# A hybrid attention and state-space kernel: norm roots on VectorE, paired projections and contexts, filler products

### What does this kernel compute?

```python
qkv = layernorm(x) @ w_qkv.T + b_qkv           # 16 heads of 8 channels
zn = z / max(norm(z), 1e-12)                   # z is q or k, by head
proj = einsum('bhtd,rhdm->rbhtm', zn, omega)   # 2 nodes x 32 features
prf = exp(clip(proj * sqrt_2s - s, -20, 20)) / sqrt(M)
feat = proj ** 2 / sqrt(M) * prf * sqrt(weight)
# causal over tokens, written as a scan in the reference:
ctx = (mask * (feat_k @ feat_q.T)).T @ [v, 1]; out = ctx / denominator
x1 = x + out @ w_out.T + b_out
```

### What does the change do?

The root of the q and k norms was a logarithm and an exponential on ScalarE and a Newton step on GpSimd; now it is an integer estimate and three Newton steps on VectorE. The first normalisation moves from ScalarE to VectorE, with fewer steps on GpSimd before it. The bias is folded into w_qkv before the rounding of the FFN weights instead of within it. All clips of sequence 0 move from VectorE to GpSimd. The buffers of features go from 2 to 4 (the features now overwrite the squares), those of the scores from 3 to 4. Pairs are numbered so that two neighbours lie in different groups of 32 rows: their projections take 32 rows each instead of 128 with zeros, and omega shrinks from 512 KB to 128 KB. The contexts of two pairs (four heads, each in its own 32 columns) are issued together. TensorE gets products of the identity that nobody reads: one before the first step, six after the q, k and v products, one after the first transposes of q and k. The orders of all five lists are also changed, in the mixer and the last FFNs by small moves that are left out here.

```diff
+ROOT_SEED, ROOT_STEPS = 1597463007.0, 3
...
-SLOT_BUFFERS = 2
-S_BUFFERS = 3
+SLOT_BUFFERS = 4
+S_BUFFERS = 4
...
-    return (4 * (pair // 2) + pair % 2, 4 * (pair // 2) + pair % 2 + 2)
+    first = 8 * (pair // 4) + 4 * (pair % 2) + pair // 2 % 2
+    return (first, first + 2)
+def rows_of(pair):
+    first = 32 * (2 * (pair // 4) + pair % 2)
+    return slice(first, first + 32)
...
-        omega = sb("omega", [P, PAIRS, P])
+        omega = sb("omega", [P, 2, P])
...
-        feat = sb("feat", [P, SLOT_BUFFERS, 2 * SEQ])
+        feat = sqf
...
             def deviation_a(b):
-                deviation(norm_a, b)
+                pool.wait_ge(norm_a.var.sem, norm_a.var.at(b, 1))
+                rstd = norm_a.rstd[:, b, 0]
+                pool.tensor_scalar(rstd, norm_a.mean_var[:, b, :, 1], LN_EPS, 1.0, ALU.add,
+                                   ALU.mult).then_inc(a_var_plus_eps.sem, 1)
+                pool.wait_ge(a_var_plus_eps.sem, a_var_plus_eps.at(b, 1))
+                pool.tensor_tensor(rstd, rstd, minus_half[:, 0:TILES], ALU.pow
+                                   ).then_inc(norm_a.dev.sem, 1)
...
-            def newton_step(b):
-                r, t = rnorm[:, b], newton_t[:, b]
-                pool.wait_ge(rnorm_rough.sem, rnorm_rough.at(b, 1))
-                pool.tensor_tensor(t, r, r, ALU.mult).then_inc(newton.sem, 1)
-                pool.wait_ge(newton.sem, newton.at(b, 1))
-                pool.tensor_tensor(t, t, sumsq_qk[:, b], ALU.mult).then_inc(newton.sem, 1)
-                pool.wait_ge(newton.sem, newton.at(b, 2))
-                pool.tensor_scalar(t, t, -0.5, 1.5, ALU.mult, ALU.add).then_inc(newton.sem, 1)
-                pool.wait_ge(newton.sem, newton.at(b, 3))
-                pool.tensor_tensor(r, r, t, ALU.mult).then_inc(rnorm_done.sem, 1)
...
             deviation_a(0)
+            constants_of_features()
             deviation_a(1)
-            constants_of_features()
+            clip(0, 0)
+            clip(0, 1)
+            clip(0, 2)
+            clip(0, 3)
+            clip(0, 4)
             residual_plus_bias(0)
+            clip(0, 5)
+            clip(0, 6)
             residual_plus_bias(1)
-            newton_step(0)
-            newton_step(1)
+            clip(0, 7)
             clip(1, 0)
...
-            def log_norm(b):
-                act.wait_ge(sumsq_max.sem, sumsq_max.at(b, 1))
-                act.activation(rnorm[:, b], sumsq_qk[:, b], ACT.Ln).then_inc(norm_log.sem, 1)
-            def root_norm(b):
-                act.wait_ge(norm_log.sem, norm_log.at(b, 1))
-                act.activation(rnorm[:, b], rnorm[:, b], ACT.Exp, scale=-0.5).then_inc(
-                    rnorm_rough.sem, 1)
...
-                    act.wait_ge(feat_done.sem, n + 1 - SLOT_BUFFERS)
+                    act.wait_ge(s_ps.sem, n + 1 - SLOT_BUFFERS)
...
-            normalise_a(0)
-            normalise_a(1)
             copy_xnt(0)
             copy_xnt(1)
             copy_qk(0)
+            square_qk(0)
+            copy_qk(1)
+            square_qk(1)
             copy_v(0)
-            square_qk(0)
+            copy_znt(0)
             copy_v(1)
-            copy_qk(1)
-            log_norm(0)
-            root_norm(0)
-            square_qk(1)
-            exp_a_log()
-            log_norm(1)
-            root_norm(1)
-            copy_znt(0)
             features_in(0, 0)
             features_in(0, 1)
+            features_in(0, 2)
+            features_in(0, 3)
             copy_znt(1)
             cross(0, 0)
-            features_in(0, 2)
-            features_in(0, 3)
-            copy_ffn_weights()
             cross(0, 1)
...
+            def normalise_a(b):
+                dve.wait_ge(norm_a.dev.sem, norm_a.dev.at(b, 1))
+                for t in range(TILES):
+                    dve.tensor_scalar(xn_a[:, b, t], xa[:, b, t], norm_a.mean_var[:, b, t, 0:1],
+                                      norm_a.rstd[:, b, 0, t:t + 1], ALU.subtract, ALU.mult
+                                      ).then_inc(norm_a.normed.sem, 1)
...
+            def root_norm(b):
+                s, r, t = sumsq_qk[:, b], rnorm[:, b], newton_t[:, b]
+                dve.wait_ge(sumsq_max.sem, sumsq_max.at(b, 1))
+                dve.tensor_scalar(r.bitcast(I32), s.bitcast(I32), -0.5, ROOT_SEED, ALU.mult,
+                                  ALU.add).then_inc(root.sem, 1)
+                for n in range(ROOT_STEPS):
+                    dve.wait_ge(root.sem, root.at(b, 3 * n + 1))
+                    dve.scalar_tensor_tensor(t, r, -0.5, r, ALU.mult, ALU.mult
+                                             ).then_inc(root.sem, 1)
+                    dve.wait_ge(root.sem, root.at(b, 3 * n + 2))
+                    dve.tensor_tensor(t, t, s, ALU.mult).then_inc(root.sem, 1)
+                    dve.wait_ge(root.sem, root.at(b, 3 * n + 3))
+                    dve.scalar_tensor_tensor(r, t, 1.5, r, ALU.add, ALU.mult
+                                             ).then_inc(root.sem, 1)
             def scale_qk(b):
-                dve.wait_ge(rnorm_done.sem, rnorm_done.at(b, 1))
+                dve.wait_ge(root.sem, root.at(b, 1 + 3 * ROOT_STEPS))
...
-            def clip(b, j):
-                n = PAIRS * b + j
-                dve.wait_ge(exp_done.sem, n + 1)
-                if n:
-                    dve.wait_ge(clipped.sem, n)
-                dve.tensor_scalar(expf[:, n % SLOT_BUFFERS], expf[:, n % SLOT_BUFFERS], EXP_LOW,
-                                  EXP_HIGH, ALU.max, ALU.min).then_inc(clipped.sem, 1)
...
             clear_values()
             statistics_a(0)
+            normalise_a(0)
             statistics_a(1)
+            normalise_a(1)
+            fold_bias()
             round_weights(0)
             round_weights(1)
             round_weights(2)
-            fold_bias()
             round_weights(3)
+            sum_squares(0)
+            root_norm(0)
             round_weights(4)
+            scale_qk(0)
+            sum_squares(1)
+            root_norm(1)
             round_weights(5)
-            sum_squares(0)
+            scale_qk(1)
             round_weights(6)
-            round_weights(7)
-            sum_squares(1)
-            scale_qk(0)
-            round_weights(8)
-            scale_weights()
-            scale_qk(1)
-            clip(0, 0)
             features(0, 0)
-            clip(0, 1)
             features(0, 1)
             mask(0, 0)
-            clip(0, 2)
+            round_weights(7)
+            round_weights(8)
+            mask(0, 1)
             features(0, 2)
-            clip(0, 3)
-            mask(0, 1)
             features(0, 3)
-            clip(0, 4)
             mask(0, 2)
...
+            def keep_busy():
+                pe.wait_ge(built, 8)
+                pe.matmul(bank[:, PROJ_BANKS[0]].rearrange("p (k t) -> p k t", t=P), ident[:],
+                          ident[:].unsqueeze(1).broadcast_to([P, 4, P]), start=True, stop=True)
...
-            def project(b, j):
-                n = PAIRS * b + j
+            def project(b, q):
                 pe.wait_ge(znt_done.sem, znt_done.at(b, 1))
-                if n >= 2:
-                    pe.wait_ge(sq_done.sem, n - 1)
-                pe.matmul(bank[:, PROJ_BANKS[n % 2]], omega[:, j], znt[:, b], start=True, stop=True
-                          ).then_inc(proj_ps.sem, 1)
+                if b or q:
+                    pe.wait_ge(sq_done.sem, PAIRS * b + 2 * q)
+                else:
+                    pe.wait_ge(attention_loaded, 16 * ATTENTION_LOADS)
+                for j in (2 * q, 2 * q + 1):
+                    pe.matmul(bank[:, PROJ_BANKS[j % 2]], omega[rows_of(j), j // 2 % 2], znt[rows_of(j), b],
+                              start=True, stop=True).then_inc(proj_ps.sem, 1)
...
-            def context(b, j):
-                n = PAIRS * b + j
-                if j == 0:
+            def context(b, q):
+                if q == 0:
                     pe.wait_ge(v_done.sem, v_done.at(b, TILES))
                     if b:
                         pe.wait_ge(att_done.sem, att_done.at(b, 0))
-                pe.wait_ge(s_diag_done.sem, n + 1)
-                pe.wait_ge(s_cross_done.sem, n + 1)
+                pe.wait_ge(s_diag_done.sem, PAIRS * b + 2 * q + 2)
+                pe.wait_ge(s_cross_done.sem, PAIRS * b + 2 * q + 2)
                 for k in range(TILES):
-                    for h in range(2):
-                        head = heads_of(j)[h]
-                        side, quarter, below = head // 8, head % 8 // 2, head % 2
-                        first = CPITCH * head - CROWS * below
-                        columns = vext[:, b, k].rearrange(
-                            "p h e -> p (h e)")[:, first:first + CTILE]
-                        o = bank[CTILE * quarter:CTILE * (quarter + 1), CONTEXT_BANK,
-                                 SEQ * side + P * k:SEQ * (side + 1)]
-                        scored = s_sb[:, n % S_BUFFERS, h]
```

(220 more changed lines are left out.)

67 lines of the change are left out of this document (29 added, 38 removed).

### Where does the old version spend its time?

One profiled execution on the slowest core, in us unless ns is written; L12 is line 12 of the kernel. 1 busy time (PEld: TensorE's weight loads), 2 busy tenths in 40 slices (PEclk: granted clock), 3 DMA queues, 4 the chain that ended last, 5 costly groups with the idle time before them and its releaser, 6 DMA issues.

```text
span 220.2 us, 2207 instructions; the slowest of 8 cores (214.5 to 220.2 us)
## 1 busy us (share of the span) xinstructions
PE 147.2 (67%) x573; PEld 74.1 (34%) x573; DVE 162.8 (74%) x299; ACT 114.6 (52%) x245; POOL 76.4 (35%) x118
## 2 busy tenths in 40 slices
PE   2527089999997968716832859584877766564543
PEld 0113036454553635605420525111123221333342
DVE  6166546655387784328899999999999998689980
ACT  0605958756665522254696549596545840633310
POOL 3433220002224105160016788264664586020600
PEclk9999658999999997666975599969797999888895
DMA  3750000000000000000069900089700000000000
GB/s 88 199 105 19 0 0 0 3 3 0 0 3 1 0 0 3 0 0 0 6 112 226 412 16 3 6 144 299 316 5 0 0 0 0 0 0 1 0 24 24
DMA packets 7677, 11.10 MB, mean 50 GB/s; under 512 B 2537, under 2 KB 5490, under 8 KB 7666
## 3 DMA queue, kind: packets, MB, share of 16 engines
q1 hardware_dynamic: 7122, 10.71, 17.5%
q10 hardware_dynamic: 544, 0.26, 0.4%
HBM read 10.64 MB, written 0.33 MB: 50 GB/s over the span
## 4 chain that ended last, share of the span: by engine, by line
PE 31%; DVE 16%; POOL 15%; DMA 12%; issue 12%; ACT 9%; SPq 3%; POOLq 0%; ACTq 0%; DVEq 0%
POOL read L548 10%; DMA c_row<-b_and_c_rows 9%; PE bank L1564 7%; PE bank L1606 4%; PE bank L1717 4%; PE bank L1579 3%; PE bank L1532 2%; DMA b_row<-w_down_dram 2%; SPq L385 2%; PE bank L1673 2%; PE bank L1646 2%; DVE ffn_qh_scale L1155 1%; DVE ffn_h L1201 1%; DVE ffn_h L1163 1%; DVE ffn_rounded L1176 1%
## 5 line engine op out<-in xcount | busy, mean ns | idle before, releaser
L1717 PE MATMUL bank<-read,ident 128*128 128x512 f32 x64 | 39.8, 733 | 13.6 <-POOL read L548 12.9
L548 POOL TENSOR_TENSOR read<-state,c_row 128x512 f32<-128x512 f32 x32 | 40.0, 1267 | 23.0 <-DVE state L1291 18.3
L1291 DVE TENSOR_TENSOR_SCAN state<-bank,drive 128x512 f32<-128x512 f32 x32 | 38.1, 1214 | 1.8 <-ACT bank L850 0.7
L850 ACT ACTIVATE bank<-conv,neg_a 128x255 f32<-128x255 f32 x64 | 27.6, 466 | 16.4 <-DVE state L1291 15.6
L1717 PEld LDWEIGHTS bank<-read,ident 128*128 128x128 f32 x64 | 11.4, 214 | 36.6 <-POOL read L548 30.6
L1280 DVE TENSOR_TENSOR drive<-bank,b_row 128x512 f32<-128x512 f32 x32 | 20.7, 672 | 0.0
L1564 PE MATMUL bank<-znt,omega 128*128 128x512 f32 x32 | 18.7, 692 | 0.9 <-ACT znt L684 0.9
L1125 DVE TENSOR_TENSOR s_sb<-bank,causal 128x512 f32<-128x512 f32 x16 | 11.0, 689 | 10.1 <-PE bank L1583 10.0
L537 POOL TENSOR_SCALAR expf<-expf 128x512 f32<-128x512 f32 x8 | 4.9, 613 | 38.6 <-ACT expf L695 38.6
L558 POOL TENSOR_SCALAR ffn_rounded<-ffn_magic 128x352 f32<-128x352 bf16 x3 | 3.6, 1206 | 33.9 <-ACT ffn_magic L747 33.9
L695 ACT ACTIVATE expf<-bank,minus_s,root2s 128x512 f32<-128x512 f32 x16 | 12.5, 781 | 5.2 <-DVE feat L1115 2.6
(11 more groups left out here) (191 smaller groups left out, 278.2 us busy)
## 6 DMA issues: line engine op xcount, KB each, us to landing
b_row<-b_and_c_rows SPq DMA_DIRECT2D x8, 512.0 KB, 10.9
c_row<-b_and_c_rows SPq DMA_DIRECT2D x8, 512.0 KB, 11.5
omega<-omega_t_dram SPq DMA_DIRECT2D x1, 512.0 KB, 8.6
xa<-x_dram ACTq DMA_DIRECT2D x2, 128.0 KB, 3.6
out_dram<-x SPq DMA_DIRECT2D x2, 128.0 KB, 1.9
wqkv<-w_qkv_t_dram SPq DMA_DIRECT2D x1, 192.0 KB
b_row<-w_down_dram SPq DMA_DIRECT2D x1, 176.0 KB, 5.1
b_row<-w_gate_dram SPq DMA_DIRECT2D x1, 128.0 KB, 5.9
```

What stands on the lines that cost most here:

```text
L548: pool.tensor_tensor(read[:, m % READ_BUFFERS], state[:, m % STATE_BUFFERS], c_row[:, s].unsqueeze(1).broadcast_to([P, DT, SEQ]), ALU.mult ...
L850: last = act.activation(decay(m)[:, c, 1:], dt[:, b, c, 1:], ACT.Exp, scale=neg_a[:, c, s:s + 1])
L1291: dve.tensor_tensor_scan(state[:, m % STATE_BUFFERS].rearrange("p c t -> p (c t)"), bank[:, FIRST_BANK[b] + m % DECAYS], drive[:, m % DRIV ...
L1717: pe.matmul(bank[:, FIRST_BANK[b] + 3], ident[:], read[:, m % READ_BUFFERS].rearrange("p c t -> p (c t)"), start=(s == 0), stop=(s == STAT ...
```

### What were the times without the change?

| what | value |
| --- | --- |
| median of 3 runs | 221.15 us (221.02 to 221.17) |
| the profiled execution's own time | 222.12 us |
| its span, slowest core | 220.2 us (others from 214.5) |
| TensorE matmul busy | 147.2 us (67%) |
| VectorE busy | 162.8 us (74%) |
| ScalarE busy | 114.6 us (52%) |
| GpSimd busy | 76.4 us (35%) |
| mean granted TensorE clock, slowest core | 0.865 |

### What was predicted before the run?

Bounds: VectorE's late start in setup, TensorE's closed chain in sequence 0's attention, contexts queued behind FFN hidden transposes in sequence 1's. Gains of 6, 4 and 6 us, 16 off 221, gave 205 us, 80% between 198 and 213.

### Faster or slower?

The kernel now needs 2.6% less time.

The changed kernel took 219.03 us (median of 20 runs, 214.42 to 222.56), the kernel before 221.27 us (20 runs, 220.44 to 222.65). The ratio of 0.974 (95% interval 0.9706 to 0.9773) is taken over those runs in which the two dies ended close together, 5 of the 20 here; by all 20 the medians stand at 0.990, and where no run is of that kind no ratio is given. So the kernel is faster, by a seventh (all runs) to a good third (those five) of what was forecast, and its runs scatter nearly four times as wide as those of the kernel before.

The account below looks back on a forecast made before the run.

Parts of the forecast that it names:

- The gain of the attention of sequence 1 with the first FFN: 0.4 us a pair, and 3 to 4 us from contexts no longer behind the hidden transposes: 6 us in all.
- scores, mask and cross: In the attention of sequence 0 these share one pair of banks and bind at about 2.25 us a pair.
- Setup: The new VectorE list reaches its first features at about 26.5 us instead of 32.64, a gain of 6 us.
- Attention of sequence 0: Some 3 us over eight pairs, 2 more at its start, 1 lost to two rounding steps: a gain of 4 us.
- Mixer and last FFNs: The mixer is bound by VectorE and row loads and moves with its start; its small reorderings count as zero.
- the strongest way to a slower kernel: Half-clock fillers and root steps use up the setup's gain, scans wait for late rows: 223 us; slower given 0.05.
- the FFN term: The 6 us gain forecast for the attention of sequence 1 and first FFN.

Follow-up runs that it names:

- with the clock held: Changed kernel plus four more filler products, three between sequence 0's first two projections and one after its first scores: 214.82 us.

### Why was the prediction wrong?

Forecast were 205 us (198 to 213); the median is 219.03 us against 221.27 for the kernel before. The direction was right; of the forecast 16 us, 2 to 6 came. Two steps failed. The clock of TensorE, which experiments show, took 4.3 of the 7.0 us that the change brings when the clock is held (221.78 before, 214.82 with the clock held, 219.15 as changed, on one chip). The gain of the attention of sequence 1 with the first FFN, which is read from traces, was forecast 7 us too high; it is the larger error of the sum.

**Main cause of the measured time: the granted TensorE clock in the attention of sequence 0.** The prediction said that projections and contexts side by side take 0.9 us a pair from TensorE and that scores, mask and cross then bind at 2.25 us a pair. That step took the full clock for granted, and it failed there. The mechanism itself holds: a core at the full clock needs 4.53 us for two pairs, 2.27 a pair. But with projections that fill 32 rows each, and a gap of 2.7 us behind the first two, the clock dropped to 1.2 GHz on every core at 24 to 28 us. Most cores get it back by 40 us; in two profiled executions one got it back at 45 us and three at 56 to 59, with TensorE busy nearly all the time. Cores that are so late need 6.61 us for two pairs. In one execution they ended at 217.1 and 217.5 us, the best core at 205.3, and 7 to 8 of these 12 us lie in the attention of sequence 0; the slowest of eight cores is the time. With the projections alone put back on 128 rows, the clock stayed at 2.4 GHz on all cores and the kernel took 215.44 us, against 219.15 for the changed kernel on the same chip. The same projections on 64 rows, with the same gap and TensorE busy as long, lost the clock on seven cores and took 224.75 us (on a chip where the kernel before took 222.51, 0.3% more than on the first). With four more filler products on 128 rows, three in the gap and one behind it, the clock stayed up as well and the kernel took 214.82 us; with these products on 32 rows it fell on six cores and the kernel took 217.26 us.

The Trainium skill, on its page "TensorE: Matmul & The Clock Gate", Part 1, says that sustained busyness of TensorE releases its throttle. This case agrees only in part, and the measurement decides: on the core that ended last TensorE was busy 98% or more of every stretch of 4 us from 28 to 56 us and the clock stayed at 0.50.

**Second cause, larger in the sum but not isolated by a run: the attention of sequence 1 with the first FFN**, forecast to gain 6 us, lost 2.3 on the median core (31.2 to 33.5 us), and 1.4 with the clock held up to 64 us. The gain was put on contexts that no longer wait behind the transposes of the FFN's hidden values. They don't (they are transposed at 76.51 us against 88 on comparable cores, and 25.8 us after those of sequence 0 instead of 28.7), but the mixer waits for something else: the FFN result of sequence 0. Its chain runs through normalisation, rounding and gate, and the faster pairs don't shorten it. In the new order of TensorE's list, the transposes of sequence 0's attention output stand behind one scores step of sequence 1 and its output projection behind another, so that 4.0 us pass from the attention output to the residual instead of 2.4. At the end, the products of both tiles with w_down run as one block of 2.8 us, at half clock, where only the second tile's stood before, 0.94 us at the full clock; from the end of the last rounding to the result 3.6 us pass instead of 2.2. These two stretches make 3.0 of the 3.4 us that this core took longer than one of the kernel before, and they are as long (4.0 and 3.5 us) on a core of the kernel with four more fillers. This reading rests on the traces; no run undid that order.

**Point by point.** Setup: the first features were forecast at 26.5 us and came at 25.6 to 26.9. The time was right; the forecast gain of 6 us was counted from the slowest core, and the median core gained 3.7. Attention of sequence 0: a gain of 4 was forecast, the median core gained 2.8, with the clock held 4.6, and two cores of eight lost 3 to 5 (31.6 and 32.8 us against 27.9 to 28.6). Mixer and last FFNs: forecast as zero; from the first FFN's result on, the median core gained 3.6, with the clock held 1.6. The forecast gave no reason for a gain there and no run traced it, so what it added is luck. What was named as the strongest way to a slower kernel, fillers at half clock and scans late, didn't happen: without the eight fillers the kernel took 218.66 us against 219.15. With the clock held, the end of the last vector instruction moved by 9.4 us on the slowest core (217.8 to 208.4), not 16. The 16 us were thus too many by the FFN term, and of the rest the clock took the larger part.

Left open: why the same program gets the clock back at 34 us on one core and at 59 on another, and how much of what still scatters (cores of 205 to 215 us with four more fillers) is the clock of later stages. From 75 to 110 us it was 0.65 to 0.82 on the cores of one execution of the changed kernel and 0.67 to 0.72 with four more fillers, against 0.76 to 0.85 in the kernel before. So part of what the FFN term lost may be clock as well. No run aimed at that.

### What carries over to other kernels?

Packing matmuls into row or column groups to run side by side makes TensorE's list shorter, its waits longer and its array emptier. Here the emptier array cost the full clock at equal gap and busy time; what the longer wait (2.66 against 1.81 us) added was not measured by itself. Ask of each stage whether the clock survives it, and look at the granted clock of every core by window, not at the mean of one. In a program on eight cores a gain that depends on the clock is worth what the unluckiest core gets of it. Where a stage has two chains, find the one that the next stage waits for before crediting a faster loop: here it was the FFN result, not the last context.

### What did the runs show of the hardware?

- With the same gap (1.80 and 1.81 us) and the same busy time (2.20 and 2.19 us in a stretch of 4), projections on 64 rows lost the full clock on seven of eight cores, those on 128 rows on none, in one profile each. All but 16 of the rows held zeros as weights in either.
- Four filler products in and behind the gap of 2.7 us of the changed kernel, with TensorE busy 94% or more from 24 to 28 us: on 128 rows the clock held on eight cores, on 32 rows on two.
- After the loss, a core stayed at 0.50 for some 28 us (28 to 56 us) with TensorE busy 98% or more, on products that, but for 3.4 us of transposes on 128 rows, fill 32 or 64 rows each or write to 32 columns each.
- Two products of 32 rows in different row groups took 1.13 us together, as one of 128 rows did, and eight of 32 columns in four groups took 0.86 us where four in two groups took 0.84, all at 2.4 GHz.
